# Two decoder layers: down ranks transposed and in rounded parts, values rounded by blocks, norms and skip term rearranged

### What is the reference?

```python
# layer 0 FFN: 32 experts, 4 chosen, each 256 -> 2 x 96 -> 256
gated = u * silu(g);  next = (einsum('TEF,EFD->TED', gated, down_proj) * router_weights[..., None]).sum(1)
# layer 1 convolution
y = causal_conv(kv, k) + kv * skip;  out = einsum('bhijl,bhil->bhjl', y, x1)
# layer 1 FFN: DFF = 704, 8 low-rank experts of rank 16, 2 chosen
base_out = (silu(gate_base) * up_base) @ Wd.T
topw, topi = top_k(softmax(xf @ Wr.T), 2)
for each expert e:
    h = silu(gate_base + xf @ Ag_e.T @ Bg_e.T * 2) * (up_base + xf @ Au_e.T @ Bu_e.T * 2)
    acc += (h @ Ad_e.T @ Bd_e.T * 2) * we[:, None]
out = base_out + acc
```

### Which lines change?

In the FFN of layer 1 `down_ranks` gives the ranks transposed: `ad1`, split into rounded part and remainder, is the stationary operand, and the hidden values of both experts are the moving one. Each hidden block is rounded by ScalarE, and its remainder made by VectorE, as the blocks come. The choice weights are spread to 128 columns for each expert by GpSimd and turned on TensorE after block 2, so that the weighed ranks need no transpose. Router and A ranks become one product of 264 columns. The transposes of `am` stand behind the second gate product.

Norms subtract the mean from a first part while the deviation is made on ScalarE, and multiply that part afterwards. In the convolution of layer 1 the bias is multiplied into the context by GpSimd, the block sum goes ahead of the convolution, and the residual is joined with the skip term on VectorE. In the FFN of layer 0 chunks 3 and 4 leave `PLAIN_DOWN`, and VectorE's weight remainders stand one chunk earlier.

```diff
--- before.py
+++ after.py
@@
 REST_ON_DVE = (4, 5, 6, 7)
-PLAIN_DOWN = (0, 1, 2, 3, 4, 7)
+PLAIN_DOWN = (0, 1, 2, 7)
 DOWN_BEHIND = (2, 4, 6, 7)
@@
         xN = sb("xN", [P, D])
-        rN = sb("rN", [P, D])
+        cb = sb("cb", [P, D])[:]
         xT = sb("xT", [P, DK, S])
@@
         dsT = work[:, 10 * 512:10 * 512 + S]
+        sel_hi, sel_lo = (moe_lo[:, i, :].rearrange("p (f m t) -> p f m t", f=FB, m=TOP1) for i in range(2))
+        ad1_hi, ad1_lo = (moe_lo[:, 2, i * FB * P:(i + 1) * FB * P].rearrange("p (f r) -> p f r", f=FB) for i in range(2))
+        ad1_rounded, ad1_rest, wm_done, wm_psum, wm_evac = (
+            sem(n) for n in ("ad1_rounded", "ad1_rest", "wm_done", "wm_psum", "wm_evac"))
+        wide_done = sem("wide_done")
+        wide = work[:, 9 * 512 + TOP1 * P:10 * 512].rearrange("p (m r) -> p m r", m=TOP1)
+        wmT = work[:, 7 * 512:7 * 512 + TOP1 * S]
+
+        def rounded_block(k, lo):
+            v, blocks = k // 2, slice(k % 2 * FH, (k % 2 + 1) * FH)
+            if v == 0:
+                return (hid_hi, hid_lo)[lo][:, blocks, :]
+            return (sel_hi, sel_lo)[lo][:, blocks, v - 1, :]
+
         pick = sb("pick", [P, TOP1, NE1])
@@
-        l1_psum, l1_shift, l1_exp, a_psum, am_done, am_psum, am_evac = (
-            sem(n) for n in ("l1_psum", "l1_shift", "l1_exp", "a_psum", "am_done", "am_psum", "am_evac"))
+        l1_psum, l1_shift, l1_exp, am_done, am_psum, am_evac = (
+            sem(n) for n in ("l1_psum", "l1_shift", "l1_exp", "am_done", "am_psum", "am_evac"))
+        cb_done, ws_done = sem("cb_done"), sem("ws_done")
         wd1_rounded, wd1_rest, hid_rounded, hid_rest = (sem(n) for n in ("wd1_rounded", "wd1_rest", "hid_rounded", "hid_rest"))
         gate1_done, up1_done, f_silu, f_mul = sem("gate1_done"), sem("up1_done"), sem("f_silu"), sem("f_mul")
-        ad_done, ds_done, ds_psum, ds_evac, bd_done = (sem(n) for n in ("ad_done", "ds_done", "ds_psum", "ds_evac", "bd_done"))
+        ad_done, ds_done, bd_done = (sem(n) for n in ("ad_done", "ds_done", "bd_done"))
@@
+            pool.wait_ge(ctxn_in, 16)
+            pool.tensor_scalar(cb, cN[:], cst[:, C_BIAS:C_BIAS + 1], None, ALU.mult).then_inc(cb_done, 1)
             pool.wait_ge(xt_done, 4 * DK)
 ...
             pool.tensor_tensor(wd1_lo, wd1[:], wd1_hi.bitcast(F32), ALU.subtract).then_inc(wd1_rest, 1)
+            pool.wait_ge(ad1_rounded, 1)
+            pool.tensor_tensor(ad1_lo, ad1, ad1_hi.bitcast(F32), ALU.subtract).then_inc(ad1_rest, 1)
+            pool.wait_ge(wm_done, 1)
+            pool.tensor_copy(wide.rearrange("p m (e r) -> p (m e) r", e=NE1),
+                             wm[:].rearrange("p m e -> p (m e)").unsqueeze(2).broadcast_to([P, TOP1 * NE1, RANK])).then_inc(wide_done, 1)
@@
             act.activation(wd1_hi, wd1[:], ACT.Copy).then_inc(wd1_rounded, 1)
+            act.wait_ge(ad1_in, 16)
+            act.activation(ad1_hi, ad1, ACT.Copy).then_inc(ad1_rounded, 1)
             deviation(4)
@@
             load_table(ACT.Silu)
+            def round_hidden(k):
+                v, c = k // 2, k % 2
+                act.wait_ge(f_mul, k + 1)
+                act.activation(rounded_block(k, 0), hid[:, v, c * FH:(c + 1) * FH, :], ACT.Copy).then_inc(hid_rounded, 1)
+
             for k in range(2 * VAR):
 ...
                 act.activation(SF[:, k % 2, :], bank[:, k % 2, 0:FH * S], ACT.Silu).then_inc(f_silu, 1)
-                if k == 0:
+                if k == 1:
                     act.wait_ge(am_psum, 1)
                     act.activation(amT.rearrange("p m w t -> p (m w t)"), bank[:, 4, :], ACT.Copy).then_inc(am_evac, 1)
-            act.activation(hid_hi, hid[:, 0, :, :], ACT.Copy).then_inc(hid_rounded, 1)
+                if k >= 2:
+                    round_hidden(k - 2)
+                if k == 3:
+                    act.wait_ge(wm_psum, 1)
+                    act.activation(wmT, bank[:, 4, 0:TOP1 * S], ACT.Copy).then_inc(wm_evac, 1)
+            round_hidden(2 * VAR - 2)
+            round_hidden(2 * VAR - 1)
             load_table(ACT.Sqrt)
-            act.wait_ge(ds_psum, 1)
-            act.activation(dsT, bank[:, 7, 0:S], ACT.Copy).then_inc(ds_evac, 1)
             deviation(5)
@@
-            def norm(summed, pieces=DK):
+            def norm(summed, ahead=P):
 ...
                 statistics(summed).then_inc(ln_var, 1)
+                dve.wait_ge(ln_var, norms[0] + 1)
+                dve.tensor_scalar(xN[:, 0:ahead], summed[:, 0:ahead], mv[:, 0:1], None, ALU.subtract)
                 link(invert_deviation())
-                for k in range(pieces):
-                    f = slice(k * D // pieces, (k + 1) * D // pieces)
-                    dve.tensor_scalar(xN[:, f], summed[:, f], mv[:, 0:1], rstd[:], ALU.subtract, ALU.mult).then_inc(xn_done, 1)
+                dve.tensor_scalar(xN[:, 0:ahead], xN[:, 0:ahead], rstd[:], None, ALU.mult).then_inc(xn_done, 1)
+                if ahead < D:
+                    dve.tensor_scalar(xN[:, ahead:D], summed[:, ahead:D], mv[:, 0:1], rstd[:], ALU.subtract, ALU.mult)\
+                        .then_inc(xn_done, 1)
@@
                     keep_down_rest(dve, c - 1)
-                if c in (2, 3, 4, 5):
-                    keep_rest(dve, c + 2)
+                if c in (1, 2, 3, 4):
+                    keep_rest(dve, c + 3)
                 if c == NM - 2:
@@
+            dve.wait_ge(cb_done, 1)
+            dve.wait_ge(xn_done, 4 * DK)
+            dve.tensor_tensor(wb, xN[:], cb, ALU.mult).then_inc(wb_done, 1)
             dve.wait_ge(xt_psum, 4 * DK)
 ...
             products1(1)
-            dve.wait_ge(ctxn_in, 16)
-            dve.wait_ge(xn_done, 4 * DK)
-            dve.scalar_tensor_tensor(wb, xN[:], cst[:, C_BIAS:C_BIAS + 1], cN[:], ALU.mult, ALU.mult).then_inc(wb_done, 1)
             dve.wait_ge(crows_in, 16)
 ...
                 dve.tensor_tensor(gated1[:, q, :], bank[:, CONV1_BANKS[q], 0:D], crows[:, q, :], ALU.mult).then_inc(o1_done, 1)
+                if q == 1:
+                    dve.wait_ge(ctxn_in, 16)
+                    dve.wait_ge(ws_psum, 1)
+                    dve.tensor_tensor(ws, bank[:, 4, 0:D], cN[:], ALU.mult).then_inc(ws_done, 1)
                 if q == 3:
-
-                    dve.wait_ge(ws_psum, 1)
-                    dve.tensor_tensor(ws, bank[:, 4, 0:D], cN[:], ALU.mult).then_inc(skip_done, 1)
+                    dve.wait_ge(ws_done, 1)
+                    dve.tensor_tensor(ws, ws, xN[:], ALU.add).then_inc(skip_done, 1)
             dve.wait_ge(o1_psum, 1)
 ...
-            shift_logits(bank[:, 7, 0:NE1], NE1, l1_psum, l1_shift)
+            shift_logits(bank[:, 5, 0:NE1], NE1, l1_psum, l1_shift)
             dve.wait_ge(l1_exp, 1)
@@
             link(dve.tensor_scalar(picks[:, 1, :], picks[:, 1, :], SCALING, None, ALU.mult))
-            dve.wait_ge(a_psum, 1)
             for m in range(TOP1):
 ...
                     ins = dve.tensor_tensor(am[:, m, w, :].rearrange("p (e r) -> p e r", e=NE1),
-                                            bank[:, 5, w * P:(w + 1) * P].rearrange("p (e r) -> p e r", e=NE1),
+                                            bank[:, 5, NE1 + w * P:NE1 + (w + 1) * P].rearrange("p (e r) -> p e r", e=NE1),
                                             picks[:, m, :].unsqueeze(2).broadcast_to([P, NE1, RANK]), ALU.mult)
@@
             link(dve.tensor_scalar(rw[:, 0:NE1], e0[:, 0:NE1], r1[:], SCALING, ALU.mult, ALU.mult))
-            link(dve.tensor_tensor(wm[:], pick[:], rw[:, 0:NE1].unsqueeze(1).broadcast_to([P, TOP1, NE1]), ALU.mult))
+            dve.tensor_tensor(wm[:], pick[:], rw[:, 0:NE1].unsqueeze(1).broadcast_to([P, TOP1, NE1]), ALU.mult).then_inc(wm_done, 1)
+            def rest_of(k):
+                v, c = k // 2, k % 2
+                dve.wait_ge(hid_rounded, k + 1)
+                dve.tensor_tensor(rounded_block(k, 1), hid[:, v, c * FH:(c + 1) * FH, :], rounded_block(k, 0).bitcast(F32),
+                                  ALU.subtract).then_inc(hid_rest, 1)
+
             for k in range(2, 2 * VAR):
                 hidden(k)
-            dve.wait_ge(hid_rounded, 1)
-            dve.tensor_tensor(hid_lo, hid[:, 0, :, :], hid_hi.bitcast(F32), ALU.subtract).then_inc(hid_rest, 1)
-            for m in range(TOP1):
-                dve.wait_ge(ad_done, m + 1)
-                ins = dve.tensor_tensor(ds[:, m, :].rearrange("p (e r) -> p e r", e=NE1),
-                                        bank[:, 5 - m, 0:P].rearrange("p (e r) -> p e r", e=NE1),
-                                        wm[:, m, :].unsqueeze(2).broadcast_to([P, NE1, RANK]), ALU.mult)
-            link(ins)
-            dve.tensor_tensor(ds[:, 0, :], ds[:, 0, :], ds[:, 1, :], ALU.add).then_inc(ds_done, 1)
+                rest_of(k - 2)
+            rest_of(2 * VAR - 2)
+            rest_of(2 * VAR - 1)
+            dve.wait_ge(ad_done, 1)
+            dve.wait_ge(wm_evac, 1)
+            link(dve.tensor_tensor(ds.rearrange("p m r -> p (m r)"), bank[:, 5, 0:TOP1 * S], wmT, ALU.mult))
```

(60 more changed lines are left out.)

### What did one profiled run look like?

One profiled execution on the slowest core, in us unless ns is written; L12 is line 12 of the kernel. 1 busy time (PEld: TensorE's weight loads), 2 busy tenths in 40 slices (PEclk: granted clock), 3 DMA queues, 4 the chain that ended last, 5 costly groups with the idle time before them and its releaser, 6 DMA issues.

```text
span 148.3 us, 2715 instructions; the slowest of 8 cores (146.5 to 148.3 us)
## 1 busy us (share of the span) xinstructions
PE 137.6 (93%) x1067; PEld 119.5 (81%) x1067; DVE 72.0 (49%) x188; ACT 65.9 (44%) x133; POOL 37.3 (25%) x42
## 2 busy tenths in 40 slices
PE   7779999989999979999999999997999999999990
PEld 7679999879999966899999967645686666999970
DVE  1003323303223666668776824699735764625623
ACT  4012433231542557996654356148961402923700
POOL 0000007960326595580000000450000960000000
PEclk9999999999999999999999999999999999999999
DMA  4799999999999999999999999610000000000001
GB/s 116 151 319 313 338 270 237 356 319 289 268 317 350 324 290 361 361 343 308 321 352 350 328 334 310 258 50 0 0 4 0 7 0 0 0 4 0 0 0 35
DMA packets 7179, 29.61 MB, mean 200 GB/s; under 512 B 768, under 2 KB 2304, under 8 KB 6144
## 3 DMA queue, kind: packets, MB, share of 16 engines
q1 hardware_dynamic: 6896, 29.32, 61.8%
q10 hardware_dynamic: 272, 0.13, 0.3%
HBM read 29.32 MB, written 0.13 MB: 199 GB/s over the span
## 4 chain that ended last, share of the span: by engine, by line
PE 67%; DMA 14%; DVE 7%; SPq 6%; ACT 2%; issue 2%; DVEq 0%
DMA ring<-w_attn 14%; PE bank L1103 6%; PE bank L983 5%; PE bank L910 4%; PE bank L1254 4%; PE bank L1305 4%; PE bank L1302 4%; PE bank L939 4%; PE bank L1071 3%; PE bank L1068 3%; PE bank L1064 3%; PE bank L949 3%; PE bank L1166 2%; PE bank L951 2%; PE bank L1311 2%
## 5 line engine op out<-in xcount | busy, mean ns | idle before, releaser
L910 PE MATMUL bank<-xT,ring 128*128 128x128 f32 x192 | 24.0, 280 | 2.2 <-DMA ring<-w_attn 2.2
L910 PEld LDWEIGHTS bank<-xT,ring 128*128 128x128 f32 x192 | 22.6, 195 | 3.3 <-DMA ring<-w_attn 3.3
L466 ACT ACT_TABLE_LOAD x10 | 12.8, 1283 | 1.4 <-PEq L1431 1.2
L750 DVE SCALAR_TENSOR_TENSOR work<-bank,rw,work 128x96 f32<-128x96 f32 x32 | 7.9, 311 | 7.0 <-PE bank L1071 6.1
L471 ACT ACTIVATE sd<-mv,eps 128x1 f32<-128x1 f32 x6 | 1.8, 294 | 20.5 <-DVE mv L626 20.5
L660 DVE COPY work<-bank 128x512 f32<-128x512 f32 x4 | 2.8, 691 | 15.7 <-PE bank L910 15.7
L352 POOL TENSOR_TENSOR conv<-cT 128x256 f32<-128x256 f32 x8 | 4.6, 612 | 22.7 <-DMA cT<-ctx_t 22.7
L983 PE MATMUL bank<-cst 128*128 128x256 f32 x38 | 9.6, 382 | 0.0
L483 ACT ACTIVATE work<-bank 128x512 f32<-128x512 f32 x4 | 2.4, 597 | 14.9 <-PE bank L910 14.9
L1103 PE MATMUL bank<-down,work 128*128 128x256 f32 x36 | 8.8, 379 | 0.0
L396 POOL TENSOR_TENSOR work<-conv,cst 128x128 f32<-128x128 f32 x2 | 0.9, 454 | 28.7 <-ACT conv L568 28.3
(11 more groups left out here) (184 smaller groups left out, 317.2 us busy)
## 6 DMA issues: line engine op xcount, KB each, us to landing
ring<-w_moe SPq DMA_DIRECT2D x8, 768.0 KB, 27.0
down<-w_down SPq DMA_DIRECT2D x4, 768.0 KB, 26.0
ring<-w_attn SPq DMA_DIRECT2D x5, 512.0 KB, 11.1
ring<-w_attn SPq DMA_DIRECT2D x2, 1024.0 KB, 17.3
wo<-w_out SPq DMA_DIRECT2D x4, 512.0 KB, 20.3
toep<-toep SPq DMA_DIRECT2D x2, 1024.0 KB, 23.1
toep<-toep SPq DMA_DIRECT2D x1, 2048.0 KB, 33.2
wo<-w_gu SPq DMA_DIRECT2D x1, 1536.0 KB, 33.7
```

The source lines that it names most:

```text
L466: act.activation(spare[:, loads[0]:loads[0] + 1], eps[:], function)
L750: ins = dve.scalar_tensor_tensor(HW[:, c % 2, f], bank[:, (2, 3, 5)[c % 3], f], rw[:, EC * c + e:EC * c + e + 1], SG[:, c % 3, f], ALU.mul ...
L910: ins = pe.matmul(bank[:, w, h * S:(h + 1) * S], wqkv[:, g, w, h, k, :], xT[:, k, :], start=(k == 0), stop=(k == DK - 1))
```

### How long did it take before?

| what | before |
| --- | --- |
| time, median of 3 | 151.39 us (151.18 to 168.84) |
| the profiled execution's own time | 150.4 us |
| its span, slowest core | 148.3 us (cores 146.5 to 148.3) |
| busy: TensorE, VectorE, ScalarE, GpSimd | 137.6, 72.0, 65.9, 37.3 us |
| chain that ended last, by engine | PE 67%, DMA 14%, DVE 7% |
| granted TensorE clock | 1.00 on the profiled core |
| TensorE busy from 62 to 82 us (first FFN) | all of it |
| first convolution product of layer 1 starts | 115.35 us |
| layer 1 router product, A ranks product start | 125.98, 126.31 us |
| low-rank blocks 2 to 5 on TensorE | 133.28 us, 5.52 us long |
| output is stored | 146.20 us |

### Did it help?

The edit cost 1.4% of the run time.

The changed kernel takes 153.25 us (median of 4, 152.61 to 153.92) against 151.28 us for the kernel before (median of 4, 151.06 to 168.84): 1.014 times as long, 95% interval 1.009 to 1.019. The profiled execution took 152.98 us; its slowest core is core 5 with a span of 151.1 us (148.0 to 151.1), where before it was core 2 with 148.3 us.

The account below looks back on a forecast made before the run. TensorE was taken to set the pace, broken by short hand-overs to VectorE and ScalarE. First FFN -0.3, norms -0.4, second convolution -1.0 and second FFN +0.4 make -1.3 us: 150.1 us, range 148.9 to 151.3.

Parts of the forecast that it names:

- the join: Convolution of layer 1: adding the skip term first saves one more TensorE switch, -0.2 us.
- The convolution: Convolution of layer 1: moving the block sum and adding the skip term first together gain 1.0 us.
- moving the block sum: Convolution of layer 1: ahead of the convolution, the block sum falls into the wait for the first products, -0.8 us.
- The first FFN: FFN of layer 0: two more chunks' down products in rounded parts, 1.08 instead of 1.30 us each; about -0.3 us.
- a delay by the earlier remainders: First FFN: the gain of about 0.3 us holds only if the earlier remainders don't delay the other work.
- The norms: Five norms: first half waits for a multiply from SBUF, not a subtract-multiply from PSUM; some 0.1 us each, -0.4 together.
- The second FFN: FFN of layer 1: gains and new waits together cost a net +0.4 us.
- the joined router product and the later transposes: Second FFN: joining the router's product with the A ranks saves about 0.3 us, the later transposes 0.2.
- the wait for GpSimd's spread and the new turning: Second FFN, after block 2: TensorE waits about 0.5 us for the spread and does 0.5 of new turning.
- shorter products of the down ranks: Second FFN, behind the blocks: down ranks shrink from 2.84 to 2.2 us.
- VectorE's last remainders and the weighing: Second FFN: down ranks wait about 0.5 us for three remainders; the weighing, some 0.8, stands bare before the last product.
- The forecast's own way to a slower end: Second FFN hand-overs to GpSimd and VectorE twice as long, early remainders slowing GpSimd's in the first FFN: about 152.4 us.

### Why was the prediction wrong?

The kernel became slower by 1.4% (1.009 to 1.019), 153.25 against 151.28 us; 150.1 us had been forecast. The main cause is one operation: VectorE's addition of the residual to the skip term in the convolution of layer 1, which lets TensorE add both in one product (the join). Both of its inputs lie in SBUF, and it took 4.53 us where 0.41 is its length, as GpSimd was computing two remainders of weights from SBUF at that time. With the join alone taken back, so that TensorE adds the residual again, and all else of the change kept, the kernel took 0.991 of the time of before (0.987 to 0.996), and the stage of the convolution 10.3 us instead of 13.0 or 14.1. With the addition kept and GpSimd's two remainders cut to 64 columns, the addition took 0.41 us, and the stage 10.3.

Point by point, with stages taken from the start of one norm's statistics to that of the next (norms 0 to 5 stand at the ends of the six blocks):

- The convolution was to become 1.0 us shorter: 0.8 by moving the block sum (the TensorE product from which the skip term is made) ahead of the convolution's products, and 0.2 by the join. It became 1.7 us longer on four cores and 2.8 on the other four (13.0 and 14.1 us against 11.30). The join is the step that failed. The 0.8 came: without the join the stage was 10.33 us, 0.97 less than before, of which some 0.12 belong to the norm at its start. The join was counted as one TensorE switch saved, and the addition that it puts on VectorE was given no cost, with no reason for that. Even with nothing in the addition's way the join saved 0.06 us (10.27 against 10.33) and not 0.2. The forecast says nothing of what GpSimd does in that stretch, though the trace of before has its remainder of the down weights there, from 117.71 to 121.23 us. The change gave GpSimd a second remainder (1.8 us) right behind the first, and the addition now starts 1.0 us into the first. In the kernel before, with one remainder, the join alone made the addition start 2.1 us into it and take 1.73 us, and the stage only 0.27 us longer. So the loss needs the parts together; how much of it the second remainder makes and how much the earlier start wasn't measured apart.
- TensorE's clock was left out. The pause of 2.4 us in front of the sums was followed by a lower granted clock on four of eight cores (0.67 on one of them from 121 to 126 us, against 1.00), and there the stage took 14.1 instead of 13.0 us. With five unused products in the pause the clock stayed at 1.00 on all six cores that had it ahead of the pause; five of them took 13.0, and the sixth, whose addition got in between the two remainders, 12.4.
- The first FFN was to gain 0.3 us. The two chunks in rounded parts did become shorter, 1.06 and 1.03 us instead of 1.30. But norm 1 to norm 2 went only from 33.39 to 33.48 us over the eight cores to 33.32 to 33.40. The remainder of chunk 4's weights, moved one step earlier on VectorE, met GpSimd's remainder of chunk 3 and took 3.10 us instead of 1.75. So VectorE's multiplication of chunk 2's hidden values by the router weights started late, and TensorE waited for it: from chunk 1's transposes to chunk 2's it took 4.14 us on core 5, and 3.73 on core 2 before. The forecast had named a delay by the earlier remainders and left it out of the sum; it expected GpSimd's remainder to be slowed, which took 3.48 us (3.50 before), while VectorE's was held.
- The norms were to gain 0.1 us each. They did: norm 2 to norm 3, where no other part of the change lies on the path, went from 23.50 to 23.37. But the new multiply, SBUF to SBUF, can be held too: on core 5 the first one took 1.16 us instead of 0.29, and norm 0 to norm 1 9.51 us instead of 8.64.
- The second FFN was to lose 0.4 us. It lost 0.33, from 21.03 to 21.36, or some 0.45 without the gain of the norm at its start. That this is close is luck. The terms of the forecast are -0.5 for the joined router product and the later transposes, +1.0 for the wait for GpSimd's spread and the new turning, -0.6 for shorter products of the down ranks, +1.3 for VectorE's last remainders and the weighing, less one transpose. In the trace of before this transpose only widens the step between two base products (their starts at 141.92 and 142.28 us) from 0.12 to 0.36 us, so the terms make +0.9 and not +0.4. The weighing was the term most oversized: it held TensorE for 0.22 us where 0.8 was counted, as six base products ran beside it. On core 5 the wait for the spread was 0.38 us of the weight load and 0.19 of the product (0.5 forecast), and the ranks waited 0.3 to 0.5 us for VectorE's last remainders (0.5 forecast). The forecast's own way to a slower end, hand-overs in this stage at twice their size, didn't come.

GpSimd's remainder in the kernel before, on core 2, which the forecast left out:

```profile
117.71 3.52 POOL L452 TENSOR_TENSOR rounded<-wd,rounded 128x1536 fp32r<-128x1536 f32 x1
```

Two more places where VectorE was held, both outside the convolution, in the timeline of the kernel after on core 5:

```profile
45.19 2.49 POOL L444 TENSOR_TENSOR toep<-toep,conv 128x512 f32<-128x512 f32 x2 [4.29 <-DMA toep<-toep]
...
46.61 1.16 DVE L672 TENSOR_SCALAR xN<-xN,rstd 128x128 f32<-128x128 f32 x1
...
62.47 3.48 POOL L389 TENSOR_TENSOR moe_lo<-ring,in_conv 128x1536 fp32r<-128x1536 f32 x1
...
64.47 3.10 DVE L389 TENSOR_TENSOR moe_lo<-ring,in_conv 128x1536 fp32r<-128x1536 f32 x1 [0.91 <-ACT in_conv L536]
...
68.40 1.75 DVE L389 TENSOR_TENSOR moe_lo<-ring,in_conv 128x1536 fp32r<-128x1536 f32 x1
```

In each case VectorE's operation runs until GpSimd's ends, plus about its own length or less: GpSimd ended at 47.68 and VectorE at 47.77, GpSimd at 65.95 and VectorE at 67.57. The last row is the same operation one chunk later, with GpSimd idle. For these two places no run took GpSimd's work away; what shows the cause is the timing. The remainder took 3.10 to 3.12 us on all eight cores. Norm 0's multiply overlapped with GpSimd on one core each in this execution, in one with the join undone and in one with five products in the pause: it took 1.16, 0.60 and 0.37 us, and ended 0.08 to 0.09 us behind GpSimd each time. On all other cores of these three it took 0.28 or 0.29.

The Trainium skill says the same in "SBUF — State Buffer", section "Who interferes with whom": "A DVE instruction with two SBUF inputs contends with a GpSimd instruction that reads SBUF" (DVE is VectorE), and one with at most one SBUF input, outside the two-port modes, doesn't. By that rule the addition has to wait and VectorE's gated products of the convolution beside it, with one input in PSUM, don't; the trace agrees, with 4.53 us against 0.42. The section also counts `tensor_scalar` among the operations that can take the pair of ports that VectorE shares with GpSimd; the trace agrees here too, with 1.16 us against 0.29 for norm 0's multiply.

### What carries over to other kernels?

Before an operation is moved to VectorE because VectorE is idle there, look at where its inputs lie and what GpSimd does at that moment: beside two GpSimd operations on SBUF, an addition of two SBUF tensors of 256 columns took 4.53 us and a product with one input in PSUM 0.42. Leave such a sum to TensorE's accumulation (with TensorE's extra product the convolution of layer 1 took 10.33 us, with an addition that nothing held 10.27), or put GpSimd's long operations where VectorE doesn't need SBUF twice (with remainders of 64 columns the addition took 0.41). That the same addition would be free with one input in PSUM wasn't run; only the products beside it speak for it. And judge parts of a change together: the join alone lengthened the convolution of layer 1 by 0.27 us, but with the second remainder and the earlier start it cost 2.7 us, and 3.7 to 3.8 where TensorE's clock fell behind the pause.

### What did the runs show of the hardware?

- An operation of VectorE that is held doesn't always get its turn when GpSimd's current operation ends. In the changed kernel the addition waited for both of GpSimd's remainders on all eight cores (4.52 to 4.54 us). With nine unused products in TensorE's pause it got in between them on three of eight cores, with five on one, and then took 2.73 to 2.76 us, while GpSimd's second remainder took 2.0 instead of 1.8.
- Norm 0's new multiply, which GpSimd held on core 5 for 1.16 us, has one tensor input only, but input and output both lie in SBUF. Where it wasn't held it took 0.29 us for 128 columns; the subtraction and multiplication of the other 128, from PSUM, took 0.41.
- A pause of 2.4 us on TensorE was followed by a granted clock of 0.50 (1.2 GHz) on four of eight cores of one execution, and by 1.00 (2.4 GHz) on the other four, with the same program. With unused products in the pause it stayed at 1.00 on all fourteen cores, of two executions, that had it ahead of the pause.
